# Moving one exponential on ScalarE and one gated product on VectorE in a fused macaron block

## The edit

The exponential that makes the decay powers is issued on ScalarE behind the relu of pair 15 of the first stage, instead of behind the high half of pair 11. In both stages the gated product of the sixth expert (e = 5) is issued on VectorE behind the low half of pair 13, so ahead of the low half of pair 14, instead of behind it; its addition stays behind the low half of pair 14 (pair 15 has no low half).

```diff
-GATE_AT = (8, 9, 10, 11, 12, 14)
+GATE_AT = (8, 9, 10, 11, 12, 13)
...
-DPOW_AT = 11
+DPOW_AT = NPAIR - 1
...
                     for e in range(NE - 2):
                         if p == GATE_AT[e]:
                             gate(k, e)
-                            add(k, e)
+                            if e < NE - 3:
+                                add(k, e)
                     if k and p == 0:
                         gate_norm(k)
+                add(k, NE - 3)
                 gate(k, NE - 2)
                 add(k, NE - 2)
                 finish(k)
```

## The program it belongs to

```python
x = x + 0.5 * ffn(layernorm(x))          # first stage
x = x + retrieval(layernorm(x))          # between the stages
x = x + 0.5 * ffn(layernorm(x))          # second stage, the same weights

def ffn(x):
    x = x + softmax_attention(x)
    gates = softmax(x @ Wg + bg)                          # 8 experts, all of them used
    hmid = relu(einsum('bsh,ehd->bsed', x, W1) + b1)      # 128 -> 512 in each expert
    eout = einsum('bsed,edh->bseh', hmid, W2) + b2        # 512 -> 128
    return x + einsum('bse,bseh->bsh', gates, eout)

def retrieval(x):
    decay = sigmoid(decay_logit)
    weights = decay ** maximum(diff - 1, 0) * (diff > 0)  # diff = s - t
    return ((x * q_scale) @ (x * k_scale).T * weights) @ x * out_scale
```

## Baseline

| what | before |
|---|---|
| time, median of 3 runs | 80.91 us |
| profiled execution, its time | 80.98 us |
| its span on the slowest core (core 3) | 79.2 us |
| TensorE matmul busy | 73.8 us, 93% of the span |
| VectorE busy | 54.4 us, 69% |
| ScalarE busy | 52.5 us, 66% |
| GpSimd busy | 25.2 us, 32% |
| TensorE clock granted on core 3 | 1.000 |
| gated product (L710), mean of one | 484 ns |
| low half (L680), mean of one | 688 ns |

### Profiler output for the unedited kernel

How to read it: one execution, slowest core, us unless ns; L and a number is a source line. 1 busy time by engine, 2 the same in 40 slices (tenths; PEclk the granted TensorE clock), 3 DMA queues, 4 the chain that set the end, 5 groups by cost and what they waited for, 6 DMA issues and landing times.

```text
span 79.2 us, 1583 instructions; the slowest of 8 cores (78.5 to 79.2 us)
## 1 busy us (share of the span) xinstructions
PE 73.8 (93%) x547; PEld 69.1 (87%) x547; DVE 54.4 (69%) x147; ACT 52.5 (66%) x131; POOL 25.2 (32%) x30
## 2 busy tenths in 40 slices
PE   4999999989999999998999699999999999999970
PEld 4988988869999999987799579899999999999950
DVE  1267736890398696997789457367857789999850
ACT  1434643899999999996060256439999998997000
POOL 1034000999999955499530300000000000000000
PEclk9999999999999999999999999999999999999999
DMA  0999999993039949700000000000006900000001
GB/s 5 273 156 178 296 315 352 306 368 126 4 56 228 394 113 226 259 0 0 0 0 0 0 0 0 0 0 8 0 4 168 356 15 0 0 0 4 0 0 66
DMA packets 2919, 8.46 MB, mean 107 GB/s; under 512 B 464, under 2 KB 864, under 8 KB 2912
## 3 DMA queue, kind: packets, MB, share of 16 engines
q1 hardware_dynamic: 2336, 7.23, 31.2%
q0 software_dynamic: 288, 1.05, 4.8%
q10 hardware_dynamic: 288, 0.09, 0.5%
HBM read 8.22 MB, written 0.15 MB: 106 GB/s over the span
## 4 chain that ended last, share of the span: by engine, by line
PE 50%; ACT 24%; DVE 9%; issue 8%; DMA 3%; POOL 2%; POOLq 1%; DVEq 0%; ACTq 0%
ACT up_ps L538 10%; ACT whi L495 7%; PE down_ps L415 5%; PE down_ps L412 5%; PE down_ps L411 5%; PE up_ps L364 5%; PE up_ps L365 4%; PE up_ps L370 4%; DMA xs<-x_rows 3%; PE up_ps L351 3%; ACT hF L538 3%; PE down_ps L312 2%; ACT hhi L545 2%; PE down_ps L399 2%; PE up_ps L280 2%
## 5 line engine op out<-in xcount | busy, mean ns | idle before, releaser
L844 POOL TENSOR_TENSOR wlo<-wraw,whi 128x512 fp32r<-128x512 f32 (+1 forms) x16 | 19.8, 1272 | 9.9 <-ACT whi L495 8.2
L538 ACT ACTIVATE hF<-up_ps,pcol 128x256 f32<-128x256 f32 x42 | 17.3, 472 | 2.1 <-PE up_ps L351 1.9
L364 PE MATMUL up_ps<-zhi,wlo 128*128 128x256 f32 x54 | 16.0, 297 | 0.0
L415 PE MATMUL down_ps<-hlo,whi 128*128 128x256 f32 x52 | 14.8, 285 | 0.5 <-DVE hlo L680 0.5
L365 PE MATMUL up_ps<-zhi,whi 128*128 128x256 f32 x54 | 15.1, 280 | 0.0
L370 PE MATMUL up_ps<-zlo,whi 128*128 128x256 f32 x54 | 15.1, 279 | 0.0
L411 PE MATMUL down_ps<-hhi,wlo 128*128 128x256 f32 x52 | 14.7, 284 | 0.0
L412 PE MATMUL down_ps<-hhi,whi 128*128 128x256 f32 x52 | 14.6, 281 | 0.0
L680 DVE TENSOR_TENSOR hlo<-hF,hhi 128x512 fp32r<-128x512 f32 x15 | 10.2, 688 | 2.9 <-ACT hhi L545 2.5
L280 PE MATMUL up_ps<-zeros 128*128 128x256 f32 x55 | 10.5, 338 | 1.2 <-DVE zeros L782 1.2
L415 PEld LDWEIGHTS down_ps<-hlo,whi 128*128 128x128 f32 x52 | 9.8, 188 | 0.9 <-DVE hlo L680 0.9
(11 more groups left out here) (128 smaller groups left out, 115.6 us busy)
## 6 DMA issues: line engine op xcount, KB each, us to landing
wraw<-experts SPq DMA_DIRECT2D x8, 512.0 KB, 11.3
gbc<-gate_rows SPq DMA_DIRECT2D x4, 512.0 KB, 5.3
whi<-experts POOLq DMA_DIRECT2D x2, 512.0 KB, 6.4
shp<-decay_shapes SPq DMA_DIRECT2D x1, 384.0 KB, 6.5
wattn<-attn_weights SPq DMA_DIRECT2D x1, 260.0 KB, 4.0
xs<-x_rows SPq DMA_DIRECT2D x1, 128.0 KB, 2.7
out_rows<-xs SPq DMA_DIRECT2D x1, 128.0 KB, 1.7
ident_t<-identity ACTq DMA_DIRECT2D x1, 64.0 KB, 2.9
```

The source lines that it names most:

```text
L364: pe.matmul(dst, w1lo[:, e, tile(d)], zhi[:, :], start=True, stop=False)
L415: last = pe.matmul(dst, w2hi[:, e, tile(d)], hlo[:, slot(k, p), cols], start=False, stop=(d == DQ - 1))
L538: act.activation(h, up, ACT.Relu, bias=pcol[:, COL_B1 + n:COL_B1 + n + 1]).then_inc(relu_done, 1)
L844: pool.tensor_tensor(wlo[:, e, n, cols], wraw[:, e, n, cols], whi[:, e, n, cols].bitcast(F32), ALU.subtract).then_inc((w1lo_done, w2lo_don ...
```

## Timing with the edit

New time over old: 0.995, so faster.

The kernel after takes 80.59 us (median of 7 runs, 80.43 to 81.99) against 80.91 us for the kernel before, timed beside it. The ratio is 0.995 with a 95% interval of 0.9929 to 0.9971, so it is faster by 0.23 to 0.57 us. The forecast was 80.70 us.

What follows compares the result with a forecast made beforehand. The prediction took TensorE to bound both stages, running dry at the end of the first. That end comes 0.2 us earlier and the second stage wins nothing: 80.91 - 0.2 = 80.7 us, range 80.45 to 80.95.

Steps and rivals of the forecast that it cites:

- the exponential holds up nothing in its new place: Behind the first stage's last relu: ScalarE idles over 3 us there, and GpSimd starts the mask only at 37.8.
- VectorE's instructions up to pair 13 gain 0.16 us: End of first stage: low half of pair 12 can start at about 33.37 instead of 33.53, gaining 0.16 us.
- TensorE would still wait for the low half of pair 14: End of first stage: TensorE still waits for that low half, so the stage ends about 0.2 us earlier.
- The step that failed in size: First stage, VectorE: with the gated product ahead, the low half of pair 14 starts at about 36.0 instead of 36.20.
- The other mis-sized term: VectorE's tail, first stage: ended level with TensorE; the gated product comes off it, so it does not take the gain back.
- the 0.2 us of the forecast: First stage ends about 0.2 us earlier; retrieval and the second stage follow 0.2 us earlier.
- The rival, that the second stage loses its margin: 0.2 us margin missing on slowest core; moved product delays TensorE in both stages, 81.1 us; slower by over 0.2%: 0.07.

## Looking back

### Why the direction was right and the gain larger than forecast

**The main cause** of the gain is the exponential's move. ScalarE set the pace at the end of the first stage: the low half of pair 14 on VectorE, and behind it the last down products on TensorE, waited for ScalarE's high half. The exponential stood ahead of it and took 0.52 us of ScalarE. With it alone moved behind the last relu the kernel's ratio to before was 0.9954 (0.9925 to 0.9982) and the mean span of a core fell by 0.51 us; with it issued twice in its old place the ratio was 1.0059 (1.003 to 1.0088) and the mean span rose by 0.47 us. The whole change, in the same series, had 0.9944 (0.9915 to 0.9974) and 0.52 us. The fold, named below, is the group of products with which TensorE takes up VectorE's running sum at the end of a stage.

**That the exponential holds up nothing in its new place**, behind the last relu, held. ScalarE waits 3.46 us behind it, and GpSimd starts the mask at 36.93 on the slowest core, when its last weight half is done, as before.

**That VectorE's instructions up to pair 13 gain 0.16 us** held: the low half of pair 13 starts 0.18 us earlier against TensorE's last up product, as the mean of eight cores.

**That TensorE would still wait for the low half of pair 14** held as well: its last down product starts 1.33 us behind the start of that low half before and 1.31 us after.

**The step that failed in size is the start of the low half of pair 14**: the forecast had it 0.2 us earlier (36.0 instead of 36.20), and it came 0.39 us earlier, as the mean of eight cores. The forecast had laid full durations end to end, 0.68 us for the low half of pair 13 and 0.48 us for the gated product, 1.16 us from one low half to the next. The trace has 0.60 and 0.40, so 1.00. The instructions overlap: with nothing to wait for, the next starts before the recorded end of the one before it. The Trainium skill says why in "Perfetto Trace Analysis", section "DVE / Act Engine Instruction": the recorded window of a VectorE or ScalarE instruction runs up to the acknowledgement of its writes, while the next may begin to prefetch once execution has finished. This case's trace agrees, with 0.60 us between starts for a row of 0.68 us.

**The other mis-sized term is VectorE's tail.** The forecast took it as level with TensorE at the end of the first stage and counted nothing for it. It was 0.15 us behind: the fold started 1.01 us after the last down product before, and 0.86 us after the change, on every core but for 0.01. With the gated product moved alone this part appeared alone (0.86 us, with the low half of pair 14 where it had been). A pair of fold products starts 0.22 us before the next one when nothing is waited for and 0.32 us when it comes behind a wait, so a few hundredths more go with it.

The parts, as means over the cores: 0.18 (VectorE up to pair 13), 0.21 (distance of the two low halves, 1.20 to 0.99), 0.01 to the last down product, 0.14 for the fold, 0.06 behind it; together 0.60 us by which the end of the first stage came earlier. The forecast had 0.16, 0.04 and nothing for the rest.

**That the measured 80.59 us lies so near the forecast 80.70 us is in part luck.** The end of the first stage gained three times the 0.2 us of the forecast, while the median of the slowest core's time moved by only 0.32 us (0.40 by the ratio, with an interval of 0.23 to 0.57).

**The rival, that the second stage loses its margin**, did not come. The down product of pair 11 did hold the moved product back a little, 0.70 us between starts instead of 0.60, but the low half of pair 14 was done 0.38 us before TensorE wanted it (0.37 to 0.38 us on all eight cores); the forecast had 0.2 us. Its own terms, 72.53 + 0.48 + 0.69 = 73.70 against 74.03, give 0.33 us, and overlap adds the rest. The second stage took 26.2 us before and after.

**Why the two moves do not add up.** Each move takes a wait from one of the two engines that meet at the fold. With the exponential moved alone TensorE's last down product starts 0.46 us earlier against its last up product, and then VectorE's tail holds the fold (1.01 us on a core where it does so fully, 0.98 on average). With both moved VectorE waits 0.45 us for TensorE's last down product on the slowest core, but the low half of pair 14 comes later than with the exponential alone, as the gated product stands ahead of it. The fold starts at 4.96 us in the one case and 4.91 to 4.94 in the other, and the times cannot be told apart. In the profiled executions the statistics of the retrieval, behind the fold, start 6.16 us behind the last up product with the exponential alone and 6.04 to 6.07 us with both, about 0.1 us in favour of both, but the mean spans over many runs (78.36 and 78.35 us) do not show it. Whether the gated product's move is worth keeping is open.

**What stays open.** The profiled execution of the kernel after gained 0.63 us in the mean span of a core and 0.34 us in the time of the whole chip. One of its cores (core 5) had its gates late: the first gated product stood idle 1.18 us for the transfer that spreads the gates, as VectorE's timeline on that core shows:

```profile
28.29 0.49 DVE L710 SCALAR_TENSOR_TENSOR down_ps<-down_ps,pcol,gbc 128x256 f32<-128x256 f32 x1 [1.18 <-DMA gbc<-gate_rows]
...
30.75 0.69 DVE L680 TENSOR_TENSOR hlo<-up_ps,hhi 128x512 fp32r<-128x512 f32 x1
```

In a second profiled execution of the same kernel, on its slowest core (core 4), the first gated product started at 27.32 and the low half of pair 10 found this idle time ahead of it:

```profile
30.37 0.69 DVE L680 TENSOR_TENSOR hlo<-up_ps,hhi 128x512 fp32r<-128x512 f32 x1 [0.65 <-ACT hhi L545]
```

On the late core that idle time is used up, and its low half of pair 13 starts 35.12 - 33.06 = 2.06 us after the last up product, against 1.75 on average; it was the slowest core. The 2.06 us alone prove nothing, as the slowest core before had the same with its gates in time. But on the other seven cores the low half of pair 10 starts 0.50 to 0.51 us behind the end of its high half, and on core 5 1.18 us; as VectorE has no idle time behind it, those 0.67 us reach the low half of pair 14. That late gates now reach the end of the stage is read from these rows and was not tested, and over many runs the slowest core gained 0.47 us, nearly what the mean core did (0.52).

The same rows show what sets the pace now. From the low half of pair 10 on VectorE has no idle time over 0.04 us until it waits for TensorE's last down product, on any of the 16 cores of the two profiled executions. By these rows a further gain on ScalarE behind pair 10 would bring nothing; that was not tried. What the low half of pair 10 itself waits for is not shown: the bracket names ScalarE, but the high half had been done for 0.50 us, before the change as well as after.

### What to carry to other kernels

When two instructions are to be placed ahead of a critical one, add the distances between starts that the trace shows for such neighbours, not the durations of the rows; here the difference was 0.16 us of a gain of 0.39 in the start of the low half of pair 14. Where two engines meet at the end of a stage, write down for each when it arrives, to 0.1 us, before calling them level: the later one sets what a gain on the other is worth, and two moves that each help alone may help no more together. An instruction with no consumer for several microseconds costs its full distance between starts (here 0.52 us) if it stands in the order of the engine that the others wait for, even one that looks only 66% busy.

### What the runs showed of the hardware

On VectorE the gated product is followed at 0.51 us by the addition that reads its result, but at 0.40 us by a low half that does not (35.72 to 36.12 on the slowest core after, against 34.27 to 34.78), though its row is 0.48 us either way. Placing an unrelated instruction between an instruction and the one that reads its result thus seems to save about 0.1 us of VectorE; this was read from the rows, not tried by itself.

On TensorE the first product behind a wait has a row of 0.39 us and the next starts 0.22 to 0.23 us after it, where a product in the stream has 0.28 us and 0.12 us. Before the change, on core 3:

```profile
36.43 0.28 PE L412 MATMUL down_ps<-hhi,whi 128*128 128x256 f32 x1
36.94 0.39 PE L415 MATMUL down_ps<-hlo,whi 128*128 128x256 f32 x1 [0.23 <-DVE hlo L680]
37.17 0.28 PE L411 MATMUL down_ps<-hhi,wlo 128*128 128x256 f32 x1
```

The two distances take 37.17 - 36.43 = 0.74 us, and 0.24 us in the stream. So this wait cost TensorE 0.50 us, where the profile puts 0.23 us of idle time beside it: what a wait costs is read from starts, not from the idle time in the brackets.
